# q and k of an attention block stored in the matmuls' row order, per batch inside the loop, with natural scores 12 steps ahead

## What was changed

The DRAM tensor now holds q and k already in the 72-row order of the matmuls: each part is stored three times, so that a half batch of q or of k comes back in one DMA with 8 heads in a row for each partition. The projection and the split are done per batch (256 tokens) instead of per chunk (512): batches 0 and 1 in the setup, the other six in the loop, one every 4 steps from step 0 on. The natural scores run 12 steps ahead, the whole next batch; the bits of the search move accordingly, and the table, the expert sums and the first expert weights are issued piece by piece inside the loop.

```diff
-        qk_dram = nc.dram_tensor("qk_parts", (2, PARTS, 2, P // 2, TOKENS), BF16).ap()
+        qk_rows = nc.dram_tensor("qk_rows", (B, 2, PARTS * PARTS, P, S), BF16).ap()
...
-        qk_f = sb("qk_f", [P, 2, 2, CHUNK])
-        qk_rest = sb("qk_rest", [P, 2, 2, CHUNK])
-        qk_parts = sb("qk_parts_sb", [P, CHUNKS, 2, PARTS, CHUNK], BF16)
+        qk_f = sb("qk_f", [P, 2, 2, S])
+        qk_rest = sb("qk_rest", [P, 2, 2, S])
+        qk_parts = sb("qk_parts_sb", [P, 2, 2, PARTS, S], BF16)
...
-        LEAD = 9
+        LEAD = 12
-        BITS_SETUP = 6
-        BIT_STEPS = (2, 1, 2, 1, 2, 1, 2, 1, 1, 1, 1, 0)
+        BITS_SETUP = 2
+        BIT_STEPS = (2, 1, 2, 1, 2, 1, 2, 1, 1, 1, 1, 1)
...
+        QK_EVERY, QK_FIRST = 4, 0
+        def qk_at(n, s, after):
+            b, r = divmod(STEPS * n + s - QK_FIRST - after, QK_EVERY)
+            return b + 2 if r == 0 and 0 <= b < B - 2 else None
...
+            if qk_at(n, s, 0) is not None:
+                keys += [("qk", qk_at(n, s, 0))]
...
 # SyncE
+            def store_part(n, i):
+                for t in range(2):
+                    rows = qk_rows[n, t].rearrange("(i j) r t -> i r j t", i=PARTS)[i] if t == 0 else \
+                        qk_rows[n, t].rearrange("(i j) r t -> j r i t", i=PARTS)[i]
+                    sp.dma_start(rows, qk_parts[:, n % 2, t, i, :].unsqueeze(1).broadcast_to([P, PARTS, S])
+                                 ).then_inc(parts_out[n % 2], 16)
+            def store_qk(n, i):
+                sp.wait_ge((part0_up, part1_up, part2_up)[i], n + 1)
+                store_part(n, i)
             def load_qk(n, half):
-                tok = slice(n * S, (n + 1) * S)
+                sp.wait_ge(parts_out[n % 2], 32 * PARTS * (n // 2 + 1))
                 heads = slice(8 * half, 8 * half + 8)
-                for i in range(PARTS):
-                    rows = slice(i * PARTS * D, (i + 1) * PARTS * D)
-                    q = qk_dram[0, i, half].rearrange("(d h) t -> d h t", d=D)[:, :, tok]
-                    sp.dma_start(q_aug[rows, n % 2, heads],
-                                 q.unsqueeze(0).broadcast_to([PARTS, D, 8, S])).then_inc(qk_in[n % 2][half], 16)
-                    k = qk_dram[1, :, half].rearrange("j (d h) t -> j d h t", d=D)[:, :, :, tok]
-                    sp.dma_start(k_aug[rows, n % 2, heads], k).then_inc(qk_in[n % 2][half], 16)
+                for t, aug in ((0, q_aug), (1, k_aug)):
+                    rows = qk_rows[n, t].rearrange("c (a d h) t -> a c d h t", a=2, d=D)[half]
+                    sp.dma_start(aug[0:KS, n % 2, heads], rows).then_inc(qk_in[n % 2][half], 16)
...
-            for c in range(CHUNKS):
-                sp.wait_ge(part2_up, c + 1)
-                for t in range(2):
-                    sp.dma_start(qk_dram[t].rearrange("g a r t -> (a r) g t")[:, :, c * CHUNK:(c + 1) * CHUNK],
-                                 qk_parts[:, c, t]).then_inc(parts_out[c], 16)
-                if c == 0:
-                    sp.wait_ge(parts_out[0], 32)
-                    load_qk(0, 0)
-                    load_qk(0, 1)
-            load_qk(1, 0)
+            for n in range(2):
+                for i in range(PARTS):
+                    store_qk(n, i)
+                load_qk(n, 0)
+                load_qk(n, 1)
...
             load_m(0, 0)
-            load_qk(1, 1)
...
-            sp.dma_start(table.rearrange("(t p) r -> p t r", p=P), xn[:]).then_inc(table_out, 16)
...
-            load_experts(0)
-            load_experts(1)
             for n in range(B):
                 for s in range(STEPS):
+                    for i in range(PARTS):
+                        if qk_at(n, s, 1 + i) is not None:
+                            store_qk(qk_at(n, s, 1 + i), i)
                     if n + 2 < B and s in (5, 11):
                         sp.wait_ge(tr_full, STEPS * n + s + 1)
                         load_qk(n + 2, s // 6)
                     if maxima_at(n, s, 1):
                         load_m(*maxima_at(n, s, 1))
+                    g = STEPS * n + s
+                    if 1 <= g < 1 + CHUNKS:
+                        store_table(g - 1)
+                    elif g < 1 + 2 * CHUNKS and g > 0:
+                        store_acc(g - 1 - CHUNKS)
+                    elif g in (1 + 2 * CHUNKS, 2 + 2 * CHUNKS):
+                        load_experts(g - 1 - 2 * CHUNKS)
...
 # GpSimd, ScalarE, VectorE and TensorE in the loop
+                    if qk_at(n, s, 2) is not None:
+                        last_part(qk_at(n, s, 2))
...
+                    if qk_at(n, s, 0) is not None:
+                        first_part(qk_at(n, s, 0))
+                    if qk_at(n, s, 1) is not None:
+                        second_part(qk_at(n, s, 1))
...
+                    if qk_at(n, s, 1) is not None:
+                        rest(qk_at(n, s, 1))
...
-            def project_qk(c):
+            def project_qk(n, q_ps, k_ps):
+                tok = slice(n * S, (n + 1) * S)
+                pe.matmul(q_ps, wqk_sb[:, 0, :], xnT[:, tok], start=True, stop=True, skip_group_check=True)
+                return pe.matmul(k_ps, wqk_sb[:, 1, :], xnT[:, tok], start=True, stop=True, skip_group_check=True)
...
+                elif what == "qk":
+                    use(key)
+                    project_qk(i, misc_ps[:, 0:S], misc_ps[:, S:2 * S]).then_inc(misc_full, 1)
```

More of the change, by code:

```diff
@@ L199, in attention_moe_block @@
         vg_up = sem("vg_up")
-        parts_out = [sem(f"parts_out{c}") for c in range(CHUNKS)]
+        parts_out = [sem("parts_out0"), sem("parts_out1")]
         x_bias_up = sem("x_bias_up")
@@ L356, in _, with store_table, store_acc @@
                          neg_ones[:].unsqueeze(1).broadcast_to([PARTS, 2 * HEADS, S])).then_inc(k_set, 16)
-            for c in range(CHUNKS):
-                sp.wait_ge(part2_up, c + 1)
-                for t in range(2):
-                    sp.dma_start(qk_dram[t].rearrange("g a r t -> (a r) g t")[:, :, c * CHUNK:(c + 1) * CHUNK],
-                                 qk_parts[:, c, t]).then_inc(parts_out[c], 16)
-                if c == 0:
-                    sp.wait_ge(parts_out[0], 32)
-                    load_qk(0, 0)
-                    load_qk(0, 1)
-            load_qk(1, 0)
-            load_m(0, 0)
-            load_qk(1, 1)
-            for c in range(1, CHUNKS):
-                sp.wait_ge(parts_out[c], 32)
-            sp.wait_ge(scores_up, 1)
-            sp.dma_start(table.rearrange("(t p) r -> p t r", p=P), xn[:]).then_inc(table_out, 16)
-            sp.wait_ge(x_bias_up, 1)
-            sp.dma_start(acc.rearrange("(t p) e -> p t e", p=P), x_bias[:]).then_inc(acc_out, 16)
-            load_experts(0)
-            load_experts(1)
+            for n in range(2):
[3 more added lines that the diff above has]
+                load_qk(n, 1)
+            def store_table(i):
+                tiles = slice(CT * i, CT * i + CT)
+                sp.wait_ge(scores_up, 1)
+                sp.dma_start(table.rearrange("(t p) r -> p t r", p=P)[:, tiles], xn[:, tiles]).then_inc(table_out, 16)
+            def store_acc(i):
+                tiles = slice(CT * i, CT * i + CT)
+                sp.wait_ge(x_bias_up, 1)
+                sp.dma_start(acc.rearrange("(t p) e -> p t e", p=P)[:, tiles], x_bias[:, tiles]).then_inc(acc_out, 16)
+            load_m(0, 0)
             for n in range(B):
                 for s in range(STEPS):
+                    for i in range(PARTS):
+                        if qk_at(n, s, 1 + i) is not None:
+                            store_qk(qk_at(n, s, 1 + i), i)
                     if n + 2 < B and s in (5, 11):
@@ L418, in _ @@
                                pattern=[[0, TILES], [1, NE]], channel_multiplier=-1).then_inc(consts_up, 1)
+            pool.memset(v_aug[:], 0.0).then_inc(v_set, 1)
+            pool.wait_ge(v_set, 1)
+            pool.memset(v_aug[:, :, :, :, D:D + 1], 1.0).then_inc(v_set, 1)
             for c in range(CHUNKS):
@@ L437, in _, with last_part @@
                       channel_multiplier=0).then_inc(consts_up, 1)
[L439 to L446, removed]
+            def last_part(n):
+                pool.wait_ge(part1_up, n + 1)
+                pool.tensor_tensor(qk_parts[:, n % 2, :, 2], qk_rest[:, n % 2], qk_parts[:, n % 2, :, 1],
                                    ALU.subtract).then_inc(part2_up, 1)
-            for c in range(CHUNKS):
-                last_part(c)
+            last_part(1)
             pool.iota(slot_row[:], pattern=[[1, CAP]], base=0, channel_multiplier=0,
@@ L469, in gather @@
                     pool.wait_ge(tok_up, e + 1)
-                    pool.wait_ge(table_out, 16)
+                    pool.wait_ge(table_out, 16 * CHUNKS)
                     if e >= 2:
@@ L482, in scatter @@
                     pool.wait_ge(misc_free, MISC["y", e] + 1)
-                    pool.wait_ge(acc_out, 16)
+                    pool.wait_ge(acc_out, 16 * CHUNKS)
                     if e > 0:
@@ L519, in take_xT @@
```

(111 more changed lines are left out.)

## The computation

```python
def attention(x, W1, b1, Wp, bp):          # x: (8, 256, 128) f32, 16 heads of 8
    h = (x @ W1 + b1).reshape(B, S, 16, 24).swapaxes(1, 2)
    q, k, v = h[..., :8], h[..., 8:16], h[..., 16:]
    w = einsum('bhqd,bhkd->bhqk', q, k) / 8 ** 0.5
    mask = tril(ones((S, S)))
    w = softmax(w * mask - (1.0 - mask) * 1e6)
    a = einsum('bhqk,bhkd->bhqd', w, v).swapaxes(1, 2).reshape(B, S, 128)
    return a @ Wp + bp

def experts(x, wg, w1, w3, w2):            # 8 experts, hidden 256, 512 tokens each
    xt = x.reshape(2048, 128)
    scores = softmax(xt @ wg)
    top_scores, sel = top_k(scores.T, 512)
    routed = xt[sel] * top_scores[..., None]
    y = (silu(routed @ w1) * (routed @ w3)) @ w2
    return zeros_like(xt).at[sel.reshape(-1)].add(y.reshape(-1, 128))

xn = layernorm(x)
out = x + attention(xn) + experts(xn)
```

## Where the time went without the edit

| what | value |
|---|---|
| time, three runs | 295.11 us median (294.08 to 296.55) |
| span of the profiled execution, which is its own time | 293.8 us |
| busy: TensorE, VectorE, GpSimd, ScalarE | 205.2, 192.1, 150.4, 111.1 us |
| first natural score, first transposed score | 38.24 us, 62.6 us |
| 38 to 62.6 us: TensorE busy, VectorE busy, clock | 9.57 us, 18.97 us, 0.50 |
| 62.6 to 81 us: the same, and the share of the DMA engines | 9.89 us, 11.46 us, 0.50, 0.66 |
| 81 to 105 us: TensorE busy, VectorE busy, clock | 18.01 us, 18.90 us, 0.64 |
| 150 to 175 us: TensorE, VectorE, GpSimd busy, clock | 22.14, 17.39, 20.24 us, 1.00 |

### One profiled run, no edit

How to read it: one execution, slowest core, us unless ns; L and a number is a source line. 1 busy time by engine, 2 the same in 40 slices (tenths; PEclk the granted TensorE clock), 3 DMA queues, 4 the chain that set the end, 5 groups by cost and what they waited for, 6 DMA issues and landing times.

```text
span 293.8 us, 4641 instructions
## 1 busy us (share of the span) xinstructions
PE 205.2 (70%) x1625; PEld 128.4 (44%) x1625; DVE 192.1 (65%) x524; ACT 111.1 (38%) x205; POOL 150.4 (51%) x183
## 2 busy tenths in 40 slices
PE   0876142637179495698797899588949995979760
PEld 0652020224145263456455566365635663736430
DVE  4977869938367895287475768637745686248543
ACT  1156510012033334155245455244522552435640
POOL 5730518002012428147747879758783698391620
PEclk9999855555556879599599999979996999779995
DMA  6003229226820213213634745435554254031247
GB/s 185 20 0 116 64 67 320 78 65 201 247 64 26 61 33 94 66 43 64 127 52 112 92 110 91 92 88 92 88 116 73 59 105 87 20 28 12 20 99 206
DMA packets 44027, 26.31 MB, mean 90 GB/s; under 512 B 2436, under 2 KB 43492, under 8 KB 44004
## 3 DMA queue, kind: packets, MB, share of 16 engines
q1 hardware_dynamic: 38371, 21.69, 24.7%
q0 software_dynamic: 5632, 4.33, 13.6%
HBM read 17.31 MB, written 8.45 MB: 88 GB/s over the span
## 4 chain that ended last, share of the span: by engine, by line
PE 35%; DMA 17%; SPq 16%; DVE 15%; issue 8%; POOL 4%; ACT 3%; POOLq 1%; DVEq 0%; ACTq 0%
DMA q_aug<-mT 11%; PE pv_ps L1108 4%; SPq L334 4%; SPq L337 4%; PE gate_ps L1145 4%; PE tr_ps L1086 3%; DVE row_m L841 3%; PE misc_ps L1155 3%; PE up_ps L1147 3%; PE nat_ps L1068 3%; SPq L323 2%; PE nat_ps L1064 2%; DMA xg<-token_table,tok_index 2%; DMA sums<-expert_sum 2%; PE pv_ps L1112 2%
## 5 line engine op out<-in xcount | busy, mean ns | idle before, releaser
L495 POOL TENSOR_SCALAR_AFFINE_SELECT probs<-probs 128x256 f32<-128x256 f32 (+1 forms) x84 | 52.8, 629 | 82.6 <-ACT probs L601 82.3
L841 DVE TENSOR_REDUCE row_m<-nat_ps 128x2 f32<-128x512 f32 (+1 forms) x96 | 64.7, 685 | 38.7 <-PE nat_ps L1068 31.1
L601 ACT ACTIVATE probs<-tr_ps 128x512 f32<-128x512 f32 x96 | 57.1, 597 | 84.5 <-PE tr_ps L1086 55.0
L486 POOL DMA_INDIRECT expert_sum<-y_sb,tok_index x32 | 51.7, 1615 | 13.7 <-ACT y_sb L574 6.9
L1086 PE MATMUL tr_ps<-q_aug,k_aug 75*128 75x256 bf16 x128 | 28.2, 308 | 23.8 <-DMA q_aug<-mT 23.5
L474 POOL DMA_INDIRECT xg<-token_table,tok_index x32 | 31.1, 973 | 6.0 <-issue 4.6
L1068 PE MATMUL nat_ps<-k_aug,q_aug 72*128 72x256 bf16 x128 | 29.6, 319 | 0.0
L1108 PE MATMUL pv_ps<-probs,v_aug 128*32 128x256 f32 x256 | 24.2, 455 | 0.4 <-DVE probs L902 0.3
L1086 PEld LDWEIGHTS tr_ps<-q_aug,k_aug 75*128 75x128 bf16 x128 | 11.9, 107 | 27.8 <-DMA q_aug<-mT 25.4
L1064 PE MATMUL nat_ps<-causal,ident 128*128 128x256 bf16 x64 | 20.0, 312 | 0.0
L994 PE MATMUL up_ps<-count,same 128*128 128x1 bf16 x30 | 5.7, 191 | 20.1 <-DVE cmp L714 20.0
(11 more groups left out here) (149 smaller groups left out, 384.1 us busy)
## 6 DMA issues: line engine op xcount, KB each, us to landing
q_aug<-qk_parts SPq DMA_DIRECT2D x48, 96.0 KB
k_aug<-qk_parts SPq DMA_DIRECT2D x48, 96.0 KB
qk_parts<-qk_parts_sb SPq DMA_DIRECT2D x8, 384.0 KB, 4.9
w_sb<-w SPq DMA_DIRECT2D x24, 128.0 KB
token_table<-xn SPq DMA_DIRECT2D x1, 1088.0 KB, 8.3
x_nat<-x SPq DMA_DIRECT2D x4, 256.0 KB, 3.9
expert_sum<-x_bias SPq DMA_DIRECT2D x1, 1024.0 KB, 9.8
xg<-token_table,tok_index POOLq DMA_INDIRECT x32, 4.1
```

The lines of the kernel that those rows point to most:

```text
L486: pool.indirect_dma_start(out=acc[:, :], out_offset=bass.IndirectOffsetOnAxis(ap=tok_index[:, e, s:s + 1], axis=0), in_=y_sb[:, e % 2, s, ...
L495: pool.affine_select(out=v, in_=v, compare_op=ALU.is_ge, fill=0.0, base=0, pattern=[[0, heads], [1, P]], channel_multiplier=-1).then_inc(p ...
L601: act.activation(probs[:, s % 6, :], tr_ps[s % 2][:], ACT.Exp).then_inc(exp_up, 1)
L841: dve.tensor_reduce(dst, nat_ps[v % 2][:].rearrange("p (h k) -> p h k", h=heads), AX_X, ALU.max).then_inc(nat_max, 1)
```

## Expected

It took one in-order issue queue to hold the kernel up to the seventh loop step, then TensorE, fullest yet waiting for row maxima. 295 - 9 - 12 - 2 + 5 = 277 us, 8 times in 10 between 266 and 290.

## On the chip

Change in run time: +4.1%.

The changed kernel took 306.96 us (median; 305.41 to 308.25), beside 294.6 us for the kernel before: a ratio of 1.041, with a 95% interval of 1.033 to 1.049. It is slower by about 4%; 277 us, and faster, had been forecast. Executions of one kernel differ by up to some 3%: times here are medians of all of them, while a ratio and its interval compare the faster executions alone, with the kernel before as measured in the same round (294.6 us here, 294.75 in experiments 1 to 4, 296.77 in 5 and 6).

The account below looks back on a forecast made before the run.

Parts of the forecast that it names:

- six steps of slack for the maxima: Loop behind 81 us: maxima made six steps ahead remove most of TensorE's 18.3 us wait; 12 us counted.
- the 18.3 us that the forecast found behind 81 us: Loop behind 81 us: TensorE's waits for row maxima, put down to their being made three steps ahead of use.
- its 9 us for the seventh step: Seventh loop step: with table, sums and weights behind the maxima, it comes near 72 us instead of 80.88, about 9 us.
- The loop's q and k: Mostly first 24 loop steps: six half-width projections, six subtractions and 36 stores to issue cost 5 us.
- The first natural score: Setup: batch 0 no longer waits behind a 512-token chunk and twelve loads; about 30 us instead of 38.24.
- the exponential of the first step: Loop start: twelve steps of some 2.3 us bring the first transposed scores to 57 or 58 us instead of 62.6.
- The 2 us for three steps less of natural scores in the last batch: Last batch: it sheds three steps of natural scores, a gain of 2 us.
- the rival: First 24 steps: 36 stores, 37 us of issue, delay loads and maxima; near 302 us; slower by over 1%: 0.12.
- 23 had been forecast: Whole kernel: the forecast gains of 9 us (seventh step), 12 us (maxima waits) and 2 us (last batch).

Follow-up runs that it names:

- experiments 1 to 4: The changed kernel with: nine steps ahead, 275.65 us; maxima turned before the output, 296.24; no q and k made in the loop, 290.93; the last two together, 279.13.
- 5 and 6: The changed kernel with the maxima split and turned three steps later, 274.65 us; with nine steps ahead and no loop q and k, 260.75 us.

## Looking back

### Why the prediction was wrong

**The main cause.** The kernel became slower because running the natural scores 12 steps ahead moved a short chain into worse steps. A half batch's row maxima are split into three parts on VectorE, turned by TensorE and sent by DMA. With a lead of 12 the split falls into steps 5 and 11 of each batch and the turn into the steps behind them, 6 and 0. There the split stands on VectorE behind an expert's gating (each of the two in every second batch), and in step 0 the turn waits as well for VectorE's division of the output, which has to free the same bank. TensorE took its matmuls in the order of the program and waited for both: in one such place it idled 1.65 us in front of the turn and began the matmuls behind it only then. Steps 0 and 6 took 5.6 us each in the middle batches, against 1.9 and 3.5 us before. With the maxima split and turned three steps later, and the scores still 12 steps ahead, the kernel took 274.65 us instead of 306.96; with nine steps ahead it took 275.65 us. So the place of the maxima cost some 30 us (32 by the times, 29 by the ratios to the kernel before), and the 12 steps showed neither a cost nor a gain of their own. How that divides is known in part: turning the maxima ahead of the output in the same steps gave back 10.7 us. That the rest is the gating is read from the chain of waits and was not tried by itself.

**The step that failed: six steps of slack for the maxima, counted as a gain of 12 us.** The forecast put TensorE's wait for the maxima's DMA down to their being made three steps ahead of their use, expected six steps to remove most of it, and put the move itself at nothing. But the formula that gives the lead also gives the step of the split and of the turn, so a lead of 12 moved both by three steps, out of a place that is free of the experts' gating into one that meets it in every second batch. The waits came back at the other end of the same chain: in batches 3 to 6 TensorE waited 7.4 us for the DMA and 8.5 us for VectorE before, and 15.2 us for VectorE and none for the DMA in the changed kernel. These batches took 119.7 us instead of 116.2. With the maxima three steps later they took 101.7 us, with 7.1 us of waits for VectorE. What the forecast should have asked is which instructions stand in front of the split on VectorE and which uses of the bank stand in front of the turn; the program's order gives both.

**The slack was not what the wait needed.** With the maxima back in the steps of the kernel before, three ahead of their use, TensorE's wait for their DMA still fell from 23.5 us in the whole span to 2.7 us. So the rest of the change removes it. Which part was not tried; in the rows a half batch's loads of q and k, which stand ahead of the maxima's DMA on SyncE, are two issues of some 0.8 us instead of six of 0.7 to 3.6 us. The size was misread too: the 18.3 us that the forecast found behind 81 us contain the 6.0 us of the wait that ended at 80.88 us, which it had already counted in its 9 us for the seventh step. 12.3 us were left.

**The wait is paid twice.** In batches 3 to 6, moving the maxima by three steps saved 18.0 us: 9.7 us of idle time on TensorE, and 8.3 us of busy time, most of it because the same matmuls ran at a mean granted clock of 0.97 instead of 0.90 (the two clocks alone would make it 7.3 us, an estimate). The clock is 2.4 or 1.2 GHz, and in the changed kernel it fell in seven of the eight half batches, mostly right behind such a wait. The Trainium skill, TensorE: Matmul & The Clock Gate, section What's actually happening, says that the clock is set by how busy TensorE has been of late; these windows agree, with TensorE busy 84% of the time at 0.90 and 91% at 0.97. The forecast had no term for it.

**The loop's q and k were mis-sized: 5 us forecast, 15 to 16 us measured.** Leaving the projection, split and stores of six batches out took 16.0 us off the changed kernel and 14.9 us off the one with nine steps ahead. The forecast took half of a projection's 1.95 us for one batch; in the second batch of the loop a projection took 2.08 us (88.81 to 90.89 us), at a granted clock of 0.50, where the 1.95 us had been at 1.00. It also added up busy and issue times only, while the work passes through TensorE, ScalarE, VectorE and GpSimd in turn; how much of the 16 us each of them sets stays open. This term alone would have left the kernel faster, as the runs of 275 us show.

**The start was better than forecast, the end worse.** The first natural score came at 31.72 us (about 30 forecast), the exponential of the first step at 49.8 us and of the seventh at 68.7 us (57 to 58 and 72 forecast for their scores): twelve steps of the setup took some 1.5 us each, not 2.3. That gain of 13 us is real, and was lost again by step 18. The 2 us for three steps less of natural scores in the last batch did not come: from its first to its last step it took 17.4 us instead of 14.3, and 14.2 with the maxima moved.

**The time of the rival was near by chance.** It said 302 us, by a queue crowded with 36 stores that delays the loads and the maxima. Two stores were issued in 1.00 us, not 2.04, and none of TensorE's transposed scores waited for a DMA. With all the stores in place and the maxima moved, the kernel was 6% faster than before.

**What the sum would have been.** With the maxima in the place that they had before, the rest of the change comes to 274.65 us, close to the 277 us of the forecast, though by two errors that cancel: it is 20 us faster with 15 to 16 us paid for the loop's q and k, so it gained some 35 us elsewhere, where 23 had been forecast, and that work cost three times what had been counted. In its profile 14.3 us of the gain lie ahead of the loop and 14.5 us in batches 3 to 6.

### What to carry to other kernels

A lead, or any offset from which several events get their step, moves all of them: before changing it, list which instructions then stand in front of each event on its in-order engine, and which other uses of a shared bank fall into the same step. When two schedules of different period run side by side (here 12 steps for a batch and 8 for an expert), place a short dependent chain at a step that the other never uses for long work. A wait that vanishes from the profile has to be looked for under another name, at the next link of the same chain, before it is counted as a gain. And before a wait is put down to too little slack, or added to a sum, see what stands ahead of it in its queue and whether another term holds it already.

### What the runs showed of the hardware

Somewhat under half of what the badly placed wait cost did not show as idle time, but as slower matmuls: in the same four batches TensorE was busy 100.5 us at a mean granted clock of 0.90 and 92.3 us at 0.97. And the issue of a store has no fixed price: in the kernel before, two stores ahead of the twelve loads took 0.92 us to issue, where six of the same size took 6.13 us behind them; two of the smaller stores of the changed kernel took 1.00 us in its loop.
